# A DLRM tower on one core: the last chunk's feature interaction split at another column, with two samples in one late matmul

## The chip, the core and the metric

The kernel runs on one core of one Trainium2 chip. The metric is the device time of one execution in microseconds, the median of several runs. The profile is of one execution. Its engines are TensorE (PE, with PEld for its weight loads), VectorE (DVE), ScalarE (ACT), GpSimd (POOL) and SyncE (SP).

## What is computed

For each of 512 samples, 27 embedding rows of 128 numbers are taken from 27 tables. Their pairwise dot products (27 x 26 / 2 = 351) and 16 dense numbers go through three layers, 367 to 512 to 256 to 1. All numbers are fp32.

```python
e = jnp.stack([tbl_0[ids[:, 0]], ..., tbl_26[ids[:, 26]]], axis=1)
interactions = jnp.einsum('bnd,bmd->bnm', e, e)
i, j = jnp.triu_indices(27, k=1)
z = interactions[:, i, j]
h = jnp.concatenate([z, dense_ctx], axis=1)
h = jnp.maximum(h @ W_top1 + b_top1, 0.0)
h = jnp.maximum(h @ W_top2 + b_top2, 0.0)
y = h @ W_top3
```

## The kernel before

The 512 samples are four chunks of 128. Every engine has a program of its own, written out by hand; semaphores are all that ties them, and the order of the calls in each program is the order of the work.

**Embeddings.** Ten small tables are picked by one-hot matmuls on TensorE (`pick`, `pick_half`) for all chunks in the first 60 us. The other 17 are gathered row by row on POOL, one indirect DMA for a table and a chunk (68 in all), into `rows`, which has room for three chunks. Each chunk's 17 gathered tables are five groups of three or four. `transposes(n)` turns group n (five for a chunk, so 15 to 19 are chunk 3's) in PSUM `tp`, two banks by turns, and DVE or ACT copies it into `embT[128, sample, table]` (`transposed(n)`); `last_transposes` does the last group of chunk 3, whose copies are `end_out`.

**Interaction.** `gram(c, h, part)` multiplies, for each sample, its embeddings with themselves: 26 weight columns, 26 moving columns, and the product stands in one of four strips of 32 PSUM partitions of `wide`. A chunk has two halves h of 64 samples and each half two parts of 32. DVE takes the products of strips 0 and 1, ACT those of strips 2 and 3, into `pairs` (four tiles of 128 rows, the operand of layer 1) and into `stage` (the lowest ten columns, which SP moves into `pairs` by four DMAs a chunk, `move(c)`, line 325).

Chunk 3 is split, so that most of it needn't wait for the last gathers. The early part leaves out the last four columns (`LATE = F - 4`, so 22 weight and moving columns): `early_part` on DVE and ACT copies stage and then tiles 0 to 2. The late part, `late_gram`, is 128 matmuls of 26 weight columns and 4 moving columns, and `late_out` copies tile 3.

**Layers.** `layer1(c, ...)` makes four blocks of 128 outputs in the four banks of `acc`, each over four tiles; `h1_blocks` evacuates them, two on DVE and two on ACT. `layer2`, `h2_block`, `layer3` and `y_row` follow. `keep_busy` is matmuls with no use of their own, put where TensorE would stand idle.

In the profile a matmul in fp32 stands as two rows (a transpose as one); in the order of instructions further down it is counted as one.

## Time and profile before

| | us |
|---|---|
| median of 3 runs (range) | 124.46 (124.19 to 125.67) |
| profiled execution, its own time | 125.4 |
| its span, from first to last instruction | 123.5 |
| TensorE busy, 1822 rows | 106.0 (86%) |
| DVE busy | 71.8 (58%) |
| ACT busy | 53.6 (43%) |
| POOL busy | 71.4 (58%) |

The profiled execution's time has 1.9 us outside the span. TensorE's mean granted clock over the span is 0.945 of full speed. Busy shares are over the whole span, and the stages have different limits: up to some 60 us TensorE picks, and behind that it takes turns with the copies and the moves.

### The profile page before, as it was taken

What the parts mean: (1) busy time and instruction counts of PE and PEld (TensorE: products, weight loads), DVE (VectorE), ACT (ScalarE), POOL (GpSimd) and SP (SyncE); (2) the same over time, 40 slices, a digit from 0 to 9 for tenths busy, and PEclk for the clock granted to TensorE, in tenths of its full rate; (3) what the DMA queues carried; (4) which work ended last, traced back from release to release, by engine and by line L of the source; (5) the groups of instructions that cost most, each with busy time, mean ns of one, the idle gap of its engine ahead of it and who ended that gap; (6) DMA issues with size and microseconds to landing.
All of it is one profiled execution on the core that took longest, in us unless ns stands there. A gap on an engine that the chain in (4) does not pass through costs nothing.

```text
span 123.5 us, 4202 instructions
## 1 busy us (share of the span) xinstructions
PE 106.0 (86%) x1822; PEld 91.6 (74%) x1822; DVE 71.8 (58%) x174; ACT 53.6 (43%) x143; POOL 71.4 (58%) x75
## 2 busy tenths in 40 slices
PE   4999999999999899999989997988199754257993
PEld 4777877878879789988869976966199754157991
DVE  5079999999998973258378233098012457054022
ACT  4168216739349702089278303097111446044021
POOL 3878787797977887878787777777783000000000
PEclk9999999999999999999999999999977999955589
DMA  2894959376451396222121221212111000000000
GB/s 52 280 246 100 295 129 272 104 202 214 100 165 50 72 374 219 69 52 62 54 74 44 66 56 49 62 48 64 53 64 46 7 0 9 7 5 5 0 0 0
DMA packets 4929, 11.64 MB, mean 94 GB/s; under 512 B 2128, under 2 KB 2308, under 8 KB 4784
## 3 DMA queue, kind: packets, MB, share of 16 engines
q1 hardware_dynamic: 2736, 6.92, 18.6%
q0 software_dynamic: 2176, 4.46, 13.2%
q8 instruction: 14, 0.23, 0.7%
q14 instruction: 3, 0.02, 0.1%
HBM read 11.24 MB, written 0.00 MB: 91 GB/s over the span
## 4 chain that ended last, share of the span: by engine, by line
PE 71%; DVE 12%; issue 8%; SPq 4%; DMA 3%; ACT 1%; POOL 0%; POOLq 0%; DVEq 0%
PE acc L378 20%; PE acc L483 13%; PE acc L419 11%; PE wide L461 9%; DVE pairs L258 5%; PE tp L432 4%; SPq L325 4%; PE wide L370 3%; PE acc L523 3%; DMA pairs<-stage 3%; PE wide L474 3%; PE acc L538 2%; DVE stage L266 2%; DVE low L647 2%; PE acc L543 2%
## 5 line engine op out<-in xcount | busy, mean ns | idle before, releaser
L358 POOL DMA_INDIRECT rows<-in_tbl_dram,idx x68 | 70.6, 1039 | 21.7 <-issue 20.4
L637 DVE TENSOR_SCALAR onehot<-wanted,rownum 125x1024 fp32r<-125x1024 f32 x40 | 27.2, 746 | 4.1 <-ACT wanted L754 4.1
L258 DVE COPY pairs<-wide 26x64 f32<-26x64 f32 (+2 forms) x80 | 16.2, 203 | 16.2 <-PE wide L461 8.6
L258 ACT COPY pairs<-wide 26x64 f32<-26x64 f32 (+2 forms) x80 | 15.5, 194 | 14.9 <-PE wide L474 7.1
L483 PE MATMUL acc<-pairs,w_sb 128*128 128x128 f32 x128 | 19.6, 323 | 2.5 <-DMA pairs<-stage 2.5
L483 PEld LDWEIGHTS acc<-pairs,w_sb 128*128 128x128 f32 x128 | 18.7, 235 | 3.1 <-DMA pairs<-stage 3.0
L378 PE MATMUL acc<-onehot,high 125*128 125x512 f32 x48 | 19.2, 437 | 0.0
L419 PE MATMUL acc<-onehot,high 125*128 125x256 f32 x64 | 17.1, 303 | 0.5 <-DVE low L647 0.5
L378 PE MATMUL acc<-onehot,low 125*128 125x512 f32 x48 | 17.3, 391 | 0.0
L461 PE MATMUL wide<-embT 128*26 128x26 f32 (+1 forms) x1024 | 13.4, 190 | 3.6 <-issue 2.3
L748 ACT CAST high<-table 125x1024 fp32r<-125x1024 f32 x10 | 10.5, 1049 | 13.4 <-PE acc L378 8.5
L461 PEld LDWEIGHTS wide<-embT 128*26 128x26 f32 (+1 forms) x1024 | 11.0, 102 | 6.5 <-issue 5.0
L419 PE MATMUL acc<-onehot,low 125*128 125x256 f32 x64 | 15.9, 282 | 0.0
L419 PEld LDWEIGHTS acc<-onehot,high 125*128 125x128 f32 x64 | 12.1, 190 | 1.6 <-issue 1.0
L378 PEld LDWEIGHTS acc<-onehot,high 125*128 125x128 f32 x48 | 9.8, 211 | 3.4 <-issue 1.4
L419 PEld LDWEIGHTS acc<-onehot,low 125*128 125x128 f32 x64 | 12.2, 191 | 0.0
L647 DVE TENSOR_TENSOR low<-table,high 125x1024 fp32r<-125x1024 f32 x10 | 11.7, 1210 | 0.0
L432 PE MATMUL tp<-ident,rows 128*128 128x128 f32 x64 | 10.0, 283 | 0.9 <-DMA rows<-in_tbl_dram,idx 0.9
L378 PEld LDWEIGHTS acc<-onehot,low 125*128 125x128 f32 x48 | 9.2, 191 | 2.0
L795 ACT ACTIVATE h<-acc,b_sb 128x128 f32<-128x128 f32 x8 | 2.9, 368 | 16.8 <-PE acc L483 16.7
L674 DVE TENSOR_SCALAR h<-acc,b_sb 128x128 f32<-128x128 f32 x8 | 2.7, 350 | 12.7 <-PE acc L483 12.6
L246 DVE COPY embT<-tp 128x384 f32<-128x384 f32 (+1 forms) x8 | 4.8, 606 | 7.1 <-PE tp L432 7.1
(39 smaller groups left out, 92.4 us busy)
## 6 DMA issues: line engine op xcount, KB each, us to landing
table<-in_tbl_dram SPq DMA_DIRECT2D x10, 448.0 KB
rows<-in_tbl_dram,idx POOLq DMA_INDIRECT x68, 2.8
w_sb<-in_w_dram SPq DMA_DIRECT2D x1, 1024.0 KB, 4.8
table<-in_tbl_dram SPq DMA_DIRECT2D x10, 52.0 KB
w_sb<-in_w_dram SPq DMA_DIRECT2D x1, 512.0 KB, 6.4
pairs<-in_dense_dram SPq DMA_DIRECT2D x4, 8.0 KB
pairs<-stage SPq DMA_DIRECT2D x4, 4.5 KB
pairs<-stage SPq DMA_DIRECT2D x4, 9.0 KB
```

What stands on the lines that cost most here:

```text
L246: return copy(embT[:, c * P:(c + 1) * P, a:b], tp[:, n % 2, 0:b - a, :].rearrange("d t b -> d b t"))
L258: last = copy(pairs[QUAD * j:QUAD * j + rows_of.shape[0], c, tiles, b0:b0 + REGION], rows_of[:, :, j:j + QUADS * (tiles.stop - tiles.start ...
L325: sp.dma_start(pairs[at:at + u1, c, 0:u1 - u0, :], stage[0:u1, c % 2, u0:u1, :]).then_inc(s_moved[c % 2], 16)
L358: pool.indirect_dma_start(rows[:, c % ROWBUFS, t, :], None, gathered[t], bass.IndirectOffsetOnAxis(ap=idx[:, c, t:t + 1].bitcast(U32), axi ...
L378: return nc.tensor.matmul(acc[:, pick_bank(p, t), :], part[:, p % 2, t, k, :], onehot[:, (HOT[p] + k) % HOTBUFS, t, :], start=start, stop= ...
L419: last = nc.tensor.matmul(acc[:, pick_bank(p, t), cols], part[:, p % 2, t, k, :], onehot[:, (HOT[p] + k) % HOTBUFS, t, cols], start=(k == ...
L432: last = nc.tensor.transpose(tp[:, n % 2, t - a, :], rows[:, c % ROWBUFS, t - K, :], ident[:, :])
L461: last = nc.tensor.matmul(products(h, columns)[QUAD * s:QUAD * s + columns, g, :], of_sample(c, s, h * REGION + g, 0, columns), of_sample( ...
L483: last = nc.tensor.matmul(h1_bank(o), w1_sb[:, r, o * P:(o + 1) * P], pairs[:, c, r, :], start=(r == 0), stop=(r == TILES - 1))
L637: nc.vector.tensor_scalar(onehot[:, n % HOTBUFS, 0:WIDTH[p], :], wanted[:, p % 2, 0:WIDTH[p], :], rownum[:, k:k + 1], None, ALU.is_equal). ...
L647: nc.vector.tensor_tensor(low[:, p % 2, t, 0:k, :], table[:, i % TABLEBUFS, 0:k, :], high[:, p % 2, t, 0:k, :].bitcast(F32), ALU.subtract) ...
L748: nc.scalar.copy(high[:, p % 2, t, 0:k, :], table[:, i % TABLEBUFS, 0:k, :]).then_inc(s_high, 1)
```

## The change

The last chunk is split at another column, its late part is done by other matmuls, and work on TensorE, DVE and ACT stands in another order.

- `LATE = F - 8`: the early part has 18 columns and needs the first three of chunk 3's five groups; the late part has eight columns, which fill tiles 2 and 3.
- The groups of every chunk have 3, 3, 3, 4 and 4 tables (before 4, 3, 3, 3 and 4).
- `embT` has a pitch of 32 floats a sample instead of 27. The five at the end of each are set to zero by DVE, for chunk 3, at the start of the kernel.
- `late_gram` takes two neighbouring samples at once: 64 weight columns (two samples with their padding) and 16 moving columns (eight of either). Products of one sample with the other are left unread. There are 64 such matmuls instead of 128, in one bank.
- `late_out` copies one tile and one strip for 32 samples at a time: 16 copies on each engine, as before, of 32 instead of 16 elements. Layer 1 of chunk 3 takes tiles 0 and 1, then tile 2, then tile 3, each when its copies are done; two of its blocks accumulate in `tp` instead of `acc`.
- `rows` is a ring of 32 gathered rows for all chunks, so from gather 32 on POOL waits for the transposes of the row 32 earlier.

```diff
-    LATE = F - QUADS
+    LATE = F - QUADS * LATE_TILES
+    LATE_COLUMNS = F - LATE
+    GROUP_STARTS = [K + n for n in (0, 3, 6, 9, 13, 17)]
...
-        rows = sb("rows", [P, ROWBUFS, F - K, D])
+        rows = sb("rows", [P, ROWBUFS, D])
...
-        embT = sb("embT", [P, B, F])
+        embT = sb("embT", [P, B, QUAD])
...
+        def late_out(copy, r, strips):
+
+            count = F - 1 if r == TILES - 1 else MOVED
+            found = wide[:, 0, 0:BLOCKS * 2 * LATE_COLUMNS].rearrange("p (g u n) -> p g u n", u=2, n=LATE_COLUMNS)
             for s in strips:
-                rows_of = products(h, F - LATE)[QUAD * s:QUAD * s + F - 1]
-                last = columns_out(copy, c, h, s, rows_of, slice(TILES - 1, TILES))
+                b0 = s // 2 * 2 * BLOCKS + s % 2
+                for j in range(QUADS):
+                    last = copy(pairs[QUAD * j:QUAD * j + count, LASTC, r, b0:b0 + 2 * BLOCKS - 1:2],
+                                found[QUAD * s:QUAD * s + count, :, s % 2, QUADS * (r - TILES + LATE_TILES) + j])
...
+                        n = c * (F - K) + t - K
+                        if n >= ROWBUFS:
+                            pool.wait_ge(s_tp, groups_before(n - ROWBUFS))
...
+                for g in range(part * (BLOCKS // 2), (part + 1) * (BLOCKS // 2)):
+                    for u in range(QUADS // 2):
+                        last = nc.tensor.matmul(wide[2 * QUAD * u:2 * QUAD * (u + 1), 0,
+                                                     g * 2 * LATE_COLUMNS:(g + 1) * 2 * LATE_COLUMNS],
+                                                two_samples(u, g, 0, QUAD).rearrange("d o t -> d (o t)"),
+                                                two_samples(u, g, LATE, F), start=True, stop=True)
...
-            keep_busy(2, 6)
+            keep_busy(2, 8)
             transposes(17)
-            layer1(2, h1_order(2)[0:2])
-            transposes(18)
-            layer1(2, h1_order(2)[2:4])
             gram(3, 0, 0)
             gram(3, 0, 1)
+            layer1(2, h1_order(2)[0:2])
+            gram(3, 1, 0)
+            layer1(2, h1_order(2)[2:4])
+            transposes(18)
+            gram(3, 1, 1)
             layer2(2, (0, 1))
-            gram(3, 1, 0)
-            gram(3, 1, 1)
+            layer2(2, (2, 3))
             last_transposes()
-            layer2(2, (2, 3))
-            late_gram(0, 0)
-            late_gram(0, 1)
             layer3(2)
-            late_gram(1, 0)
-            late_gram(1, 1)
+            late_gram(0)
+            late_gram(1)
...
+            nc.vector.memset(embT[:, LASTC * P:B, F:QUAD], 0.0).then_inc(s_padded, 1)
...
-            early_part(0)
-            early_part(1)
+            early_stage(1)
             dve.wait_ge(s_tp, END + 1)
             end_out(nc.vector.tensor_copy, 0).then_inc(s_embend[0], 1)
             h2_block(2)
-            for h in range(REGIONS):
-                dve.wait_ge(s_lategram, h + 1)
-                late_out(nc.vector.tensor_copy, LASTC, h, (0, 1)).then_inc(s_late[0], 1)
-                if h == 0:
-                    y_row(2)
+            early_columns(1)
+            y_row(2)
+            late_part()
```

The two places where it moves most follow as instructions. On TensorE, from the matmuls that keep it busy to the last transposes, first before (`wide<-embT` is the interaction, `acc<-pairs,w_sb` layer 1, `acc<-h,w_sb` layer 2, `tp<-ident,rows` transposes):

```order
L512 MATMUL acc<-ident 128x128 x6
L432 MATMUL tp<-ident,rows 128x128 x3
L483 MATMUL acc<-pairs,w_sb 128x128 x8
L432 MATMUL tp<-ident,rows 128x128 x3
L483 MATMUL acc<-pairs,w_sb 128x128 x8
L461 MATMUL wide<-embT 22x22 x64
L523 MATMUL acc<-h,w_sb 128x128 x4
L461 MATMUL wide<-embT 22x22 x64
L442 MATMUL tp<-ident,rows 128x128 x4
L523 MATMUL acc<-h,w_sb 128x128 x4
```

and now, the same stretch of the changed kernel:

```order
L543 MATMUL acc<-ident 128x128 x8
L457 MATMUL tp<-ident,rows 128x128 x3
L486 MATMUL wide<-embT 18x18 x64
L512 MATMUL acc<-pairs,w_sb 128x128 x8
L486 MATMUL wide<-embT 18x18 x32
L512 MATMUL acc<-pairs,w_sb 128x128 x8
L457 MATMUL tp<-ident,rows 128x128 x4
L486 MATMUL wide<-embT 18x18 x32
L554 MATMUL acc<-h,w_sb 128x128 x8
L467 MATMUL tp<-ident,rows 128x128 x4
```

The first half of the early part has moved ahead of layer 1, the second half is spread over its blocks, and layer 2 stands in one piece.

On DVE, from the copies of chunk 3's early part to the end of its late part, before (`stage<-wide` and `pairs<-wide` are copies of products, `embT<-tp` of transposes):

```order
L266 COPY stage<-wide 10x10x16 x2
L258 COPY pairs<-wide 22x3x16 x8
L251 COPY embT<-tp 128x128x2
L679 TENSOR_SCALAR h<-acc,b_sb 128x128
L258 COPY pairs<-wide 26x16 x8
L684 COPY y_sb<-acc 1x128
L258 COPY pairs<-wide 26x16 x8
```

and now:

```order
L281 COPY stage<-wide 10x10x16 x2
L266 COPY embT<-tp 128x128x2
L717 TENSOR_SCALAR h<-acc,b_sb 128x128
L273 COPY pairs<-wide 18x2x16 x8
L722 COPY y_sb<-acc 1x128
L311 COPY pairs<-wide 22x32 x8
L311 COPY pairs<-wide 26x32 x8
```

The eight early copies of the second half have moved behind the copy of the last transposes and behind h2's.

## Rows read from the trace of the kernel before

**Rows 1.** The chain that ended last, 84 to 92 us: start, length, work

```profile
85.01 0.33 DVE stage L266
...
87.65 1.81 DMA pairs<-stage
...
89.50 2.63 PE acc L483 x16
```

**Rows 2.** Timeline, 95 us to the end: start, length, engine, line, work, idle before

```profile
95.23 1.17 PE L461 MATMUL wide<-embT 128*22 128x22 f32 x119
...
97.05 0.25 PE L461 MATMUL wide<-embT 128*22 128x22 f32 x9 [0.65 <-issue]
...
100.71 0.33 PE L461 MATMUL wide<-embT 128*22 128x22 f32 x18 [1.29 <-issue]
...
104.07 1.10 PE L474 MATMUL wide<-embT 128*26 128x4 f32 x95 [1.55 <-DVE embT L251]
...
107.57 0.40 PE L474 MATMUL wide<-embT 128*26 128x4 f32 x33 [2.40 <-issue]
...
111.85 0.64 PE L474 MATMUL wide<-embT 128*26 128x4 f32 x39 [1.99 <-issue]
...
112.43 6.54 PE L483 MATMUL acc<-pairs,w_sb 128*128 128x128 f32 x32
...
118.33 0.80 DVE L674 TENSOR_SCALAR h<-acc,b_sb 128x128 f32<-128x128 f32 x2 [4.35 <-PE acc L483]
...
120.62 0.35 DVE L679 TENSOR_SCALAR h<-acc,b_sb 128x128 f32<-128x128 f32 x1 [1.49 <-PE acc L523]
...
121.68 0.28 DVE L684 COPY y_sb<-acc 1x128 f32<-1x128 f32 x1 [0.71 <-PE acc L531]
```

**Rows 3.** DMA queues, 98.3-98.5 us, then 105.1-105.3 us: packets, MB, share

```profile
q8 instruction: 1, 0.02, 29.8%
...
q8 instruction: 1, 0.02, 29.9%
```

**Rows 4.** Windows: length, busy PE, PEld, DVE, ACT, POOL (instructions), clock, DMA share, GB/s

```profile
90.70:94.00 3.30, 3.30 (x18) 3.30 (x17) 0.91 (x2) 0.37 (x1) 2.57 (x3) 0.52 0.20 60
...
94.20:104.00 9.80, 6.38 (x286) 5.67 (x284) 5.30 (x23) 5.22 (x23) 0.00 (x0) 1.00 0.04 11
...
104.40:107.80 3.40, 0.98 (x104) 0.83 (x94) 0.00 (x0) 0.00 (x0) 0.00 (x0) 1.00 0.04 11
...
107.90:118.00 10.10, 8.11 (x169) 7.84 (x157) 2.94 (x17) 2.63 (x16) 0.00 (x0) 0.50 0.01 3
```

**Rows 5.** Timeline again, for prices, 71 to 109 us

```profile
71.83 3.84 PE L483 MATMUL acc<-pairs,w_sb 128*128 128x128 f32 x32 [0.27 <-DMA pairs<-stage]
...
86.75 0.55 PE L432 MATMUL tp<-ident,rows 128*128 128x128 f32 x3 [0.90 <-DMA rows<-in_tbl_dram,idx]
...
87.33 0.54 ACT L246 COPY embT<-tp 128x384 f32<-128x384 f32 x1 [1.52 <-PE tp L432]
...
98.02 1.69 DVE L258 COPY pairs<-wide 22x48 f32<-22x48 f32 x8
...
103.50 0.47 DVE L251 COPY embT<-tp 128x256 f32<-128x256 f32 x1
...
108.08 1.42 DVE L258 COPY pairs<-wide 26x16 f32<-26x16 f32 x8 [3.89 <-PE wide L474]
```

**Rows 6.** Timeline, first 5 us, and two places of the gathers

```profile
1.24 1.76 DVE L686 MEMSET pairs<- 128x2048 f32 x1 [1.24 <-PEq L889]
...
2.94 0.40 DVE L690 CAST ids_f<-ids_int 10x512 fp32r<-10x512 int32 x1
...
4.48 1.22 PE L370 MATMUL wide<-ids_f,chooser 10*128 10x512 f32 x2
...
35.20 0.93 PE L432 MATMUL tp<-ident,rows 128*128 128x128 f32 x7
...
60.49 0.94 POOL L358 DMA_INDIRECT rows<-in_tbl_dram,idx  x1 [0.30 <-issue]
```

More of the change, by code:

```diff
@@ L197, in h1_order, with h1_bank @@
             return (0, 1, 2, 3) if c % 2 == 0 else (2, 3, 0, 1)
-        def h1_bank(o):
-            return acc[:, o, 0:P]
+        def h1_bank(c, o):
+            return tp[:, o, 0, :] if c == LASTC and o < 2 else acc[:, o, 0:P]
         def h2_bank(c, o):
-            return h1_bank(h1_order(c)[o])
+            return h1_bank(c, h1_order(c)[o])
         def y_bank(c):
@@ L241, in of_sample, with row, groups_before @@
             return embT[:, sample(c, s, g):sample(c, s, g) + 1, a:b].rearrange("d o t -> d (o t)")
+        def row(c, t):
+            return rows[:, (c * (F - K) + t - K) % ROWBUFS, :]
+        def groups_before(n):
+            c, t = n // (F - K), n % (F - K) + K
+            return c * NG + sum(a <= t for a, b in GROUPS)
         def emb_out(copy, n):
@@ L353, in _ @@
             for c in range(CHUNKS):
-                if c == ROWBUFS:
-                    pool.wait_ge(s_tp, NG)
                 for q, (a, b) in enumerate(GROUPS):
-                    for t in range(a - K, b - K):
+                    for t in range(a, b):
+                        n = c * (F - K) + t - K
+                        if n >= ROWBUFS:
+                            pool.wait_ge(s_tp, groups_before(n - ROWBUFS))
                         pool.indirect_dma_start(
-                            rows[:, c % ROWBUFS, t, :], None, gathered[t],
-                            bass.IndirectOffsetOnAxis(ap=idx[:, c, t:t + 1].bitcast(U32), axis=0),
+                            row(c, t), None, gathered[t - K],
+                            bass.IndirectOffsetOnAxis(ap=idx[:, c, t - K:t - K + 1].bitcast(U32), axis=0),
                         ).then_inc(s_gath[c][q], 16)
@@ L465, in gram, with late_gram @@
                     last.then_inc(s_gram, 1)
-            def late_gram(h, part):
-                for e in range(2):
-                    pe.wait_ge(s_embend[e], 1)
-                    pe.wait_ge(s_pairs[e], REGIONS * LASTC + h + 1)
-                for g in range(part * (REGION // 2), (part + 1) * (REGION // 2)):
-                    for s in range(QUADS):
-                        last = nc.tensor.matmul(products(h, F - LATE)[QUAD * s:QUAD * s + F - 1, g, :],
-                                                of_sample(LASTC, s, h * REGION + g, 0, F - 1),
-                                                of_sample(LASTC, s, h * REGION + g, LATE, F), start=True, stop=True)
+            def late_gram(part):
+                if part == 0:
+                    pe.wait_ge(s_padded, 1)
+                    for e in range(2):
+                        pe.wait_ge(s_embend[e], 1)
+                        pe.wait_ge(s_emb[e], (END + 1 - e) // 2)
+                        pe.wait_ge(s_pairs[e], REGIONS * LASTC + 1)
+                for g in range(part * (BLOCKS // 2), (part + 1) * (BLOCKS // 2)):
[4 more added lines that the diff above has]
+                                                two_samples(u, g, LATE, F), start=True, stop=True)
                 if part == 1:
@@ L482, in layer1_tiles @@
                 for r in tiles:
-                    last = nc.tensor.matmul(h1_bank(o), w1_sb[:, r, o * P:(o + 1) * P], pairs[:, c, r, :],
+                    last = nc.tensor.matmul(h1_bank(c, o), w1_sb[:, r, o * P:(o + 1) * P], pairs[:, c, r, :],
                                             start=(r == 0), stop=(r == TILES - 1))
@@ L493, in bank_free @@
                 before = h1_order(c - 1)
-                if o == before[0]:
+                if c == LASTC and o < 2:
+                    pe.wait_ge(s_embend[o], 1)
+                elif o == before[0]:
                     pe.wait_ge(s_yout, c)
@@ L511, in keep_busy @@
                 for _ in range(times):
-                    nc.tensor.matmul(h1_bank(o), ident[:, :], ident[:, :], start=True, stop=True)
+                    nc.tensor.matmul(h1_bank(c, o), ident[:, :], ident[:, :], start=True, stop=True)
             def layer2(c, steps=range(OB1)):
@@ L667, in early_part, with early_columns, late_part @@
                     last.then_inc(s_stage[0], 1)
+            def early_columns(h):
                 early_out(nc.vector.tensor_copy, h, (0, 1)).then_inc(s_pairs[0], 1)
+            def late_part():
+                dve.wait_ge(s_lategram, 1)
+                for r in range(TILES - LATE_TILES, TILES):
+                    late_out(nc.vector.tensor_copy, r, (0, 1)).then_inc(s_late[0], 1)
             def h1_blocks(c, blocks):
@@ L788, in early_part, with early_columns, late_part @@
                     last.then_inc(s_stage[1], 1)
+            def early_columns(h):
                 early_out(nc.scalar.copy, h, (2, 3)).then_inc(s_pairs[1], 1)
+            def late_part():
+                act.wait_ge(s_lategram, 1)
+                for r in range(TILES - LATE_TILES, TILES):
+                    late_out(nc.scalar.copy, r, (2, 3)).then_inc(s_late[1], 1)
             def h1_blocks(c, blocks):
@@ L846, in _ @@
             h2_block(2)
-            for h in range(REGIONS):
-                act.wait_ge(s_lategram, h + 1)
-                late_out(nc.scalar.copy, LASTC, h, (2, 3)).then_inc(s_late[1], 1)
+            early_columns(1)
+            late_part()
             h1_blocks(LASTC, h1_order(LASTC))
```

66 lines of the change are left out of this document (38 added, 28 removed).

## The prediction

> **What bounds the kernel now.** I read the chain of waits first, then the timeline from 84 us to the end, then the DMA queues and the clock at the places where TensorE stood still. The chain shows that layer 1 of chunk 2 begins at 89.50, when the last of the four stage moves has landed (87.65 + 1.81 = 89.46) [rows 1]. From there to the end TensorE, its operands and its instructions are the path; gathers, SP and the two copying engines only matter where TensorE waits for them. So the change is priced on the 34 us behind 89.5.
>
> In that stretch the reader is to see three things in the timeline [rows 2]. First, a dense run of small matmuls stops for "issue" four times, before 97.05 (0.65 us), 100.71 (1.29), 107.57 (2.40) and 111.85 (1.99): 6.3 us in which nothing is waited for that has a semaphore. From 100.71 to the next stop stand 18 + 4 transposes + 8 of layer 2 + 95 = 125 rows. Shortly before a stop the queue for instructions moves one packet, at 98.3 to 98.5 and at 105.1 to 105.3 [rows 3], and both times TensorE goes on 2.4 us behind it. I read that as instructions arriving in blocks of about 126 matmul rows (a row has its weight load with it), the next block asked for within the present one. From the two packets, the request seems to go out some 36 rows into a block, and the block to be there about 3.5 us later (an estimate: 98.4 is 1.3 us behind the start of a block, 105.2 is 1.1 us behind the wait that ended at 104.07, and 2.4 us follow). Slow rows hide this, small ones don't.
>
> Second, the clock [rows 4]: 1.00 (2.4 GHz) from 94.2 to 104.0, where TensorE is busy 6.38 of 9.80 us, then 0.98 busy of 3.40 us, and behind that 0.50 (1.2 GHz) until 118; also 0.52 from 90.7 to 94.0, behind the idle wait for the moves. The last 32 rows of layer 1 take 6.54 us at the low level, where 32 like them took 3.84 at the high one [rows 2, 5]. Third, the late matmuls begin only at 104.07, because the engines copy eight 22x48 pieces (1.69 us) before they copy the last transposes (103.50) [rows 2, 5].
>
> **The change, part by part.** Durations are from the profiled execution (125.4 us, span 123.5, so 1.9 outside it; the median is 0.9 below).
>
> *The early part ahead of layer 1.* It now has 18 columns and needs three transpose groups, whose last row is gathered one gather sooner than in before, where that group's transposes (86.75) waited for it. Four more busy rows move the third group to about 86.3; it takes 0.55, its copy 0.54 [rows 5], so 128 rows may start at 87.45. Rows of 22 columns come every 9 ns (119 in 1.17, less the last one's own length) [rows 2], so they end at 88.6, 0.85 us before the moves land: the cost is nothing, the wait for the moves hides it. If that cover went, each us late would cost one.
>
> *Layer 1 of chunk 2 to layer 2.* From 89.5: 16 rows at 120 ns (3.84/32) [rows 5] are 1.9, 64 small rows 0.6, 16 rows 1.9, four transposes 0.5, 64 small rows 0.6: 95.0. Full clock is assumed here, since the 1.15 us of small rows fill the hole that came before 0.52 (otherwise +1.2: the first 16 took 2.63 instead of 1.9 [rows 1]). Counting blocks of 126 from the old stops puts borders 23 rows into the first half of the early part, 6 into the third quarter, 49 into the last, and some 87 rows into the late matmuls. Only the third may stop: asked for at about 91.8, there at 95.3, reached at 94.9: 0.4. So 95.4, where before reached the same state at about 101, with half-clock rows and two stops between.
>
> *To the late matmuls.* Layer 2, 16 rows at 120 ns: 97.4. Last transposes 0.5, the copies of them 0.47 [rows 5] and hand-overs: 98.45. DVE's copy of h2 and layer 3 take 1.06 (from 120.62 to the y copy at 121.68 in the tail of before [rows 2]): 99.5. The early columns of the second half no longer stand in front; they run on the copying engines while layer 3 and the late rows run on TensorE. Saved up to here: 104.07 - 99.5 = 4.6.
>
> *The late matmuls.* 256 rows become 128, with 64 weight columns and 16 moving columns. No row of before has this shape. From above: 128 columns and 128 moving take 120 ns a row, so 64 loaded one at a time take at most 60, 7.7 us in all. From below: 9 ns, 1.15 us. But 26 columns would by the same measure take 24 ns alone and come every 9 to 11.5 (95 rows in 1.10 [rows 2]), so narrow loads go side by side in the array. Two samples' columns take half of it (64 of 128 output partitions), so two at a time: 30 ns, 3.85 us, which I take, being nearest to how the 26-column rows behave. A border falls at row 87 (99.5 + 2.6 = 102.1) with its block there at about 102.4: 0.3. End: 103.7.
>
> *Late columns, layer 1, the end.* 16 copies of 32 elements on each engine. 26x16 took 178 ns each (1.42/8), 22x48 211 (1.69/8) [rows 5]: 195, so 1.55 for either tile: 105.3 and 106.85. The two early tiles (16 rows, 1.9) run to 105.6 and tile 2 (8 rows, 0.95) to 106.6, under the copies; the moves of chunk 3 need about 4.1 us (85.34 to 89.46 [rows 1]) from about 95.9, so they are there by 100. Tile 3: 107.8 at the full clock. Before, the last layer 1 row ended at 112.43 + 6.54 = 118.97, and the span 4.5 us later. I take 4.5: 112.3.
>
> *Costed at nothing.* The padding's memset is 640 elements a partition against 2048 in 1.76 us, so about 0.55; DVE's cast ends at 3.34 and TensorE wants it at 4.48 [rows 6], 1.1 us of cover. The ring of 32 gathered rows makes POOL wait for old transposes, with every later gather behind it: gather 41, at 60.49, needs a group transposed by 36.13 [rows 6], 24 us earlier, so it never waits while rows keep these times. Pitch 32 instead of 27 changes the strides of the copies into embT; no row shows that stride. I bound it at ±0.05 us a copy, with five on the path.
>
> Sum: 4.6 before the late rows, and 14.9 (104.07 to 118.97) becoming 8.3, so 6.6 behind: 11.2 off 123.5, 112.3, with 1.9 outside it 114.2, less 0.9 for the median: **113.3 us**.
>
> **A rule that speaks against it.** The rows show 26-column loads every 9 to 11.5 ns [rows 2]. The Trainium skill, "TensorE: Matmul & The Clock Gate", section "LDWEIGHTS (loading the stationary operand)", says that a load's time goes with its columns alone, columns / 1.2 in ns. By that figure 128 loads of 64 are 6.8 us against 5.5 us for 256 of 26, an estimate from the page, and wider loads would be a loss. The trace does not agree that loads add up so: 95 rows of 26 stand in 1.10 us. What it bears out is that the loads of separate strips overlap; whether those of two 64-column halves do, no run here shows. The first rival is that rule at work in this kernel.
>
> **Rivals.**
> *Wide loads go one at a time.* 128 rows at 60 ns end at 107.2 instead of 103.7; the stop in them vanishes. For it: each load covers two strips. Against it: the 26-column rows. 113.3 + 3.5 = 116.8 us.
>
> *The clock falls at the end.* Thin moving columns and the stop make the late stretch look idle, as after 104.4. Then layer 1 runs at 204 ns a row (6.54/32): 16 rows of the late tiles x 84 ns are 1.4, the early tiles push them by another 0.9, and late rows and layer 2 lose about 1.5 as estimate: +3.8, 117.1 us. For it: before the fall at 107.9 TensorE was busy 0.98 of 3.40 us, and the late stretch is again thin. Against it: the stretch that stayed at 1.00 had 6.38 of 9.80 [rows 4], and the changed one should have more.
>
> *Slower than before.* Both at once, by one mechanism: wide loads in single file keep the moving side idle, the clock is halved from layer 2 of chunk 2 on, and the loads slow with it. At 102 ns a row (half of 204) the late matmuls take 13.1 from 100.6, layer 1 all its 6.5 behind them, the end 5.3: a span of 125.5, 2.0 over before, 126.5 us. It decides from about 87 ns a row on. Against it: 26-column late rows kept about 13 to 16 ns at half clock (39 in 0.64 [rows 2]).
>
> *The early part doesn't get ahead.* Should the gathers slip by over 0.85 us, it holds up layer 1; one gather (1.25 us, as POOL's rows lie apart) costs 0.4: 113.7, inside the forecast.
>
> **How the numbers follow.** Forecast 113.3, chance 0.57, its own range 111 to 115.3; single-file loads 0.15 (116.8); low clock at the end 0.20 (117.1); slower 0.03 (126.5); others 0.05. The range is 110.7 to 118.0: the low end for rows that come faster than 30 ns and no stops, the high one past both middle rivals with some 0.9 above the dearer; some 0.85 lies in it. A measurement here tells about 2% from no change, 122.0 to 126.9: faster than that 0.94, within it 0.05, slower 0.01.
>
> **What would show it.** Small rows of 18 columns ending before layer 1 of chunk 2 starts near 89.5; late rows every 30 ns, starting near 99.5; at most 1 us of stops for issue behind 89.5 instead of 6.3; a clock of 1.00 from 90 to the end; two groups of eight late copies of about 1.55 us; layer 1's last row near 108. The forecast is wrong if late rows take 60 ns, if the clock reads 0.5 after 104, or if stops for issue return at other places.

## The result, and the profile after

The changed kernel takes 117.7 us (median of 4 runs, 117.17 to 118.54) against 125.06 for the kernel before in the same session: a ratio of 0.944, interval 0.933 to 0.955. A second set of runs gave 118.68 against 124.06 (0.954, 0.948 to 0.961). Medians are over all executions; a ratio compares only those close to the fastest of their kernel, so it is not the quotient of the two medians. The changed kernel is faster, by 5.4 to 7.4 us and not by the 11.2 forecast: 117.7 lies outside the 111 to 115.3 that the forecast gave itself and at the upper end of the whole range, 110.7 to 118.0. The profiled execution took 118.54, its span 116.7.

The chain of waits of the changed kernel, 87 to 97 us (start, length, work), which answers to [rows 1]:

```profile
87.07 0.71 SPq L349
...
89.37 3.68 DMA pairs<-stage
...
93.09 3.54 PE acc L512 x16
```

Chunk 2's layer 1 still waits for the last of the four moves, but that lands at 93.05, not at 89.46 as in before. SP issues the first move 1.71 us later (87.07; in before 85.36), each issue takes it some 0.75 us as before, and the last one needs 3.68 us to land instead of 1.81. (A landing is counted here from the start of the move's own issue to its semaphore.)

TensorE's timeline of the changed kernel, which answers to [rows 2] (L486 with 18 columns is the early part, L512 layer 1, L502 the late matmuls), and one row of DVE:

```profile
87.64 0.52 PE L457 MATMUL tp<-ident,rows 128*128 128x128 f32 x3 [0.45 <-ACT embT L261]
88.88 2.84 PE L486 MATMUL wide<-embT 128*18 128x18 f32 x128 [0.72 <-issue]
93.09 3.54 PE L512 MATMUL acc<-pairs,w_sb 128*128 128x128 f32 x16 [1.37 <-DMA pairs<-stage]
96.56 0.70 PE L486 MATMUL wide<-embT 128*18 128x18 f32 x64
97.20 2.05 PE L512 MATMUL acc<-pairs,w_sb 128*128 128x128 f32 x16
...
103.90 3.91 PE L502 MATMUL wide<-embT 128*64 128x16 f32 x128
...
107.86 3.17 DVE L311 COPY pairs<-wide 22x32 f32<-22x32 f32 x16 [2.77 <-PE wide L502]
...
111.63 0.61 PE L512 MATMUL tp<-pairs,w_sb 128*128 128x128 f32 x4
```

Three things are to be seen. The 128 early rows take 2.84 us, where the 64 behind them take 0.70. The first 16 rows of layer 1 take 3.54 us and the second 16, the same work, 2.05. And behind 93.09 no row waits for "issue" any more, where the kernel before lost 6.3 us to it.

Windows of the changed kernel (columns as in [rows 4]): the clock is 0.55 in the stretch of the slow 16 rows, and 1.00 in the late matmuls.

```profile
92.60:96.40 3.80, 3.31 (x16) 3.31 (x16) 1.94 (x10) 1.49 (x9) 1.81 (x2) 0.55 0.22 56
104.00:108.00 4.00, 4.00 (x130) 3.97 (x131) 1.16 (x6) 1.03 (x6) 0.00 (x0) 1.00 0.04 8
```

DMA queues of the changed kernel, 90.4 to 90.6 us and then 92.0 to 92.3 (packets, MB, share of 16 engines' time):

```profile
q8 instruction: 1, 0.02, 38.6%
...
q1 hardware_dynamic: 2, 0.00, 1.9%
```

The first is a block of instructions, below called an instruction packet: 38.6% of 0.2 us of 16 engines are 1.2 us of one DMA engine. The second are the last two packets of the moves. All the other packets of the fourth move run from 90.7 to 91.0; these two come 1.2 us later (92.16 and 92.21), and with them the landing.

**Where the 4.4 us went** (span 116.7 against the forecast 112.3): layer 1 of chunk 2 starts at 93.09 and not at 89.5 (+3.6), its first 16 rows take 3.54 and not 1.9 (+1.6), and what follows them takes 20.1 instead of 20.9 (-0.8). From layer 1's start to the end the change took the stretch from 34.0 (123.5 - 89.5) to 23.6 us, 10.4 off; 3.6 were lost ahead of it.

### The profile page after: what moved, and what is told of

The parts are those of the page before. It is cut to its first block, busy times and chain, and to the rows that moved or that the text cites. A ratio compares the mean times of both kernels' runs of the same rounds, so it can differ in the third digit from the quotient of the medians.

```text
span 116.7 us, 3951 instructions
## 1 busy us (share of the span) xinstructions
PE 106.6 (91%) x1698; PEld 91.3 (78%) x1698; DVE 72.8 (62%) x175; ACT 52.4 (45%) x143; POOL 72.2 (62%) x75
## 4 chain that ended last, share of the span: by engine, by line
PE 80%; DVE 9%; DMA 3%; issue 3%; SPq 2%; ACT 1%; POOL 1%; POOLq 0%; DVEq 0%
PE acc L403 21%; PE acc L512 12%; PE acc L444 11%; PE wide L486 10%; PE acc L554 6%; PE tp L457 5%; PE wide L395 4%; PE wide L502 3%; DMA pairs<-stage 3%; DVE pairs L311 3%; PE acc L569 3%; DVE low L678 2%; SPq L349 2%; PE acc L574 2%; PE acc L562 2%
## 5 line engine op out<-in xcount | busy, mean ns | idle before, releaser
L383 POOL DMA_INDIRECT rows<-in_tbl_dram,idx x68 | 71.4, 1050 | 21.7 <-issue 19.8
L668 DVE TENSOR_SCALAR onehot<-wanted,rownum 125x1024 fp32r<-125x1024 f32 x40 | 27.2, 745 | 4.1 <-ACT wanted L792 4.0
L273 DVE COPY pairs<-wide 26x64 f32<-26x64 f32 (+1 forms) x64 | 13.3, 208 | 9.9 <-PE wide L486 6.0
L403 PE MATMUL acc<-onehot,low 125*128 125x512 f32 x48 | 18.2, 413 | 0.0
L486 PE MATMUL wide<-embT 128*26 128x26 f32 (+1 forms) x1024 | 15.2, 189 | 3.0 <-issue 1.1
L486 PEld LDWEIGHTS wide<-embT 128*26 128x26 f32 (+1 forms) x1024 | 12.0, 101 | 6.8 <-issue 5.0
L512 PE MATMUL acc<-pairs,w_sb 128*128 128x128 f32 x112 | 15.7, 299 | 1.8 <-DMA pairs<-stage 1.4
L512 PEld LDWEIGHTS acc<-pairs,w_sb 128*128 128x128 f32 x112 | 14.5, 210 | 2.4 <-DMA pairs<-stage 1.8
L273 ACT COPY pairs<-wide 26x64 f32<-26x64 f32 (+1 forms) x64 | 12.7, 198 | 8.4 <-PE wide L486 7.6
L457 PEld LDWEIGHTS tp<-ident,rows 128*128 128x128 f32 x64 | 7.4, 141 | 1.3 <-issue 0.8
L554 PE MATMUL acc<-h,w_sb 128*128 128x128 f32 x64 | 8.3, 281 | 0.0
```

The costliest lines, as they stand in the source:

```text
L273: last = copy(pairs[QUAD * j:QUAD * j + rows_of.shape[0], c, tiles, b0:b0 + REGION], rows_of[:, :, j:j + QUADS * (tiles.stop - tiles.start ...
L383: pool.indirect_dma_start(row(c, t), None, gathered[t - K], bass.IndirectOffsetOnAxis(ap=idx[:, c, t - K:t - K + 1].bitcast(U32), axis=0), ...
L403: return nc.tensor.matmul(acc[:, pick_bank(p, t), :], part[:, p % 2, t, k, :], onehot[:, (HOT[p] + k) % HOTBUFS, t, :], start=start, stop= ...
L457: last = nc.tensor.transpose(tp[:, n % 2, t - a, :], row(c, t), ident[:, :])
L486: last = nc.tensor.matmul(products(h, columns)[QUAD * s:QUAD * s + columns, g, :], of_sample(c, s, h * REGION + g, 0, columns), of_sample( ...
L512: last = nc.tensor.matmul(h1_bank(c, o), w1_sb[:, r, o * P:(o + 1) * P], pairs[:, c, r, :], start=(r == 0), stop=(r == TILES - 1))
```

## The experiments

Medians are set against the kernel before in the same session (124.1 to 125.1).

### The early rows behind layer 1's first half

```diff
             transposes(17)
+            layer1(2, h1_order(2)[0:2])
             gram(3, 0, 0)
             gram(3, 0, 1)
-            layer1(2, h1_order(2)[0:2])
```

DVE and ACT take their blocks of layer 1 ahead of the early copies, accordingly.

> The changed kernel with one part undone: the first half of the early part (128 small rows) stands behind the first two blocks of chunk 2's layer 1, and DVE and ACT take the blocks' outputs first. In the changed kernel those rows took 2.84 us instead of the 1.15 forecast, the last stage move of chunk 2 took 3.68 us to land instead of 1.81, and the 16 layer 1 rows behind it ran at half clock (3.54 us). Theory A (the rows and the moves slow each other): the moves land in 1.8 to 2.0 us again, layer 1 starts 1.7 us sooner, the rows take 1.2 us, but stand on the path; time within 1 us of the changed kernel. Theory B (the landing and the slow rows are chance, or come from the gathers): the landing may be anything from 1.8 to 3.7 us whatever the order; the kernel is slower than the changed one by about 1.2 us, the small rows that nothing hides any more.

119.83 us, ratio 0.960 (0.951 to 0.970), 2.1 us above the changed kernel's 117.7. The chain:

```profile
89.16 2.06 DMA pairs<-stage
```

and the timeline:

```profile
91.27 2.73 PE L512 MATMUL acc<-pairs,w_sb 128*128 128x128 f32 x16 [3.31 <-DMA pairs<-stage]
93.93 2.21 PE L486 MATMUL wide<-embT 128*18 128x18 f32 x192
...
106.42 2.33 PE L502 MATMUL wide<-embT 128*64 128x16 f32 x40 [0.68 <-issue]
```

The move lands in 2.06 us, and 192 early rows take 2.21 us (11.5 ns each) behind the moves' flight; with the early part at this place neither the long landing nor the slow rows came. What this order gains there it loses further on: the late rows stop for 0.68 us, the last 40 of them and the layer 1 rows behind come at half clock.

### Matmuls that fill the hole

```diff
             gram(3, 0, 1)
+            keep_busy(2, 6)
             layer1(2, h1_order(2)[0:2])
```

> The changed kernel with six more matmuls of no use (12 rows, about 1.4 us) between the first half of the early part and chunk 2's layer 1, where TensorE stood idle for 1.4 us ahead of 16 rows at half clock. If that idle time is what halved the clock: the clock stays 1.00 from 93 to 96, the 16 rows take 2.0 us instead of 3.5 and the kernel is 1 to 1.6 us faster than the changed one. If the clock falls for another reason (the small rows count for little): the 16 rows still take 3.5 us and the time is within 0.3 us of the changed kernel, or slower where the added rows run past the landing.

117.19 us, 0.941 (0.933 to 0.948): the 1 to 1.6 us that were expected over the changed kernel (117.7) did not come. The landing is as long as it was, by the chain:

```profile
88.95 3.87 DMA pairs<-stage
```

and the first 16 rows are at full clock, by the timeline:

```profile
92.86 2.05 PE L512 MATMUL acc<-pairs,w_sb 128*128 128x128 f32 x16
```

The half clock costs 1.5 us there; about 0.9 of it is lost again further on, where here the clock falls in the late matmuls (they take 4.21 us, and 8 rows of layer 1 at 106.33 take 2.08 instead of 1.16): from layer 1's start to the end 23.0 us against 23.6.

### One sample to a late matmul

```diff
-                    for u in range(QUADS // 2):
...
-                                                two_samples(u, g, 0, QUAD).rearrange("d o t -> d (o t)"),
-                                                two_samples(u, g, LATE, F), start=True, stop=True)
+                    for s in range(QUADS):
...
+                                                of_sample(LASTC, s, g, 0, F - 1),
+                                                of_sample(LASTC, s, g, LATE, F), start=True, stop=True)
```

The late copies take their strips accordingly.

> The changed kernel with one part undone: the late part takes one sample in a matmul, 26 weight columns and 8 moving columns, 256 rows instead of 128, copied by as many copies of as many elements. If the worth of two samples is in the instruction blocks: the late rows come every 9 to 12 ns, 2.6 us, but one or two stops for issue of 2 to 2.4 us come back, so the late stretch takes 5 to 7 us instead of 3.9 and the kernel is 1 to 3 us slower than the changed one. If the stops do not come back: 2.6 us, so 1.3 us faster. The clock may fall behind the stops, at 2 to 3 us more.

116.92 us, 0.936 (0.925 to 0.946). By the timeline, the 256 rows need 4.76 us with a stop, 128 two-sample rows 3.91:

```profile
91.28 2.05 PE L512 MATMUL acc<-pairs,w_sb 128*128 128x128 f32 x16
...
100.70 2.25 PE L502 MATMUL wide<-embT 128*26 128x8 f32 x216
104.96 0.50 PE L502 MATMUL wide<-embT 128*26 128x8 f32 x40 [2.00 <-issue]
```

Row for row the wide matmuls are the dearer ones (3.91 us against 2.75 without the stop); they win by half the instructions. The median shows no gain of theirs: in this profile, with the same early part, the moves had landed by 91.28 and layer 1 started 1.8 us sooner than in the changed kernel. That was the clue for the next runs: its instruction packet came at 90.2, too, but all 20 packets of the last move passed between 90.5 and 90.8.

### The kernel before with the pitch, the padding and the ring

```diff
-ROWBUFS = 3
+ROWBUFS = 32
...
-        embT = sb("embT", [P, B, F])
+        embT = sb("embT", [P, B, QUAD])
...
+            nc.vector.memset(embT[:, LASTC * P:B, F:QUAD], 0.0)
```

> The kernel before with only what was costed at nothing: embT at pitch 32 with the padding's memset, and the ring of 32 gathered rows with its waits on POOL. If they cost nothing, as forecast: the time of before within 0.6 us, and chunk 2's moves issued near 85.3 us. If the pitch or the ring is what put the changed kernel 1.7 us behind at that place (87.05): 1 to 2 us slower than before, with slower copies into embT or waits on POOL to show for it.

125.21 us against 125.01: no difference, so "costed at nothing" holds for the time. The moves were issued from 86.08, not near 85.3. The last one landed in 2.55 us, with no instruction packet between 82.9 and 92.3, as the chain shows:

```profile
88.38 2.55 DMA pairs<-stage
```

### Without chunk 3's gathers

```diff
-            for c in range(CHUNKS):
+            for c in range(LASTC):
```

TensorE's waits for them go as well; chunk 3 is computed from old rows.

> The changed kernel without the 17 gathers of chunk 3 (its transposes take rows that the ring still holds), so no gather is in flight behind about 75 us. Theory C (the gathers slow the small rows and hold up the moves): the 128 rows ahead of layer 1 take 1.2 us instead of 2.8 and the last move of chunk 2 lands in 1.8 us. Theory D (an instruction packet does: it takes one of the 16 DMA engines for over 1 us): the rows stay at 2.4 to 2.8 us, and the landing is 1.8 to 2.1 or 3.7 us, the latter only when the packet is on its way between 89 and 91 us.

The timeline:

```profile
87.71 1.43 PE L486 MATMUL wide<-embT 128*18 128x18 f32 x128 [0.72 <-issue]
91.75 3.44 PE L512 MATMUL acc<-pairs,w_sb 128*128 128x128 f32 x16 [2.61 <-DMA pairs<-stage]
```

and the chain:

```profile
88.12 3.59 DMA pairs<-stage
```

and the DMA queues, 89.2 to 89.4 us and then 90.6 to 90.8 (columns as above):

```profile
q8 instruction: 1, 0.02, 43.3%
...
q1 hardware_dynamic: 2, 0.00, 3.4%
```

118.52 us in one run. The early rows halve (1.43 us), so the gathers in flight slow them; the landing stays at 3.59, with an instruction packet at 89.25 and again two packets some 1.0 us behind the others. So it isn't the gathers that make the landing long. The instruction packet takes 1.39 us (43.3% of 0.2 us of 16 engines), until 90.63, and the two late packets come at 90.62 and 90.69.

### Instruction blocks moved by 50 rows

```diff
+            for _ in range(25):
+                nc.tensor.matmul(acc[0:1, 0, 0:1], ident[:, 0:1], ident[:, 0:1], start=True, stop=True)
             pe.wait_ge(s_chooser, 1)
```

> The changed kernel with 25 one-column matmuls (50 rows, under 1 us, in TensorE's wait at the start), which move every border between instruction blocks 50 rows forward in the program, so that no packet of instructions is asked for between chunk 2's last transposes and layer 1. Theory D: the last move of chunk 2 lands in 1.8 to 2.1 us in every look, no straggler packet, layer 1 starts at the end of the small rows, the time is 0.5 to 1.5 us below the changed kernel; if block borders also are what slows the small rows, these take 1.2 to 1.5 us and it is 2 us. Theory B (chance): the same time as the changed kernel within 0.5 us.

122.3 us, from 117.61 to 123.35, so no ratio is drawn from it. The count of blocks holds within some rows: a stop came behind row 102 of the early part, 126 rows behind the stop before it, where by 23 - 50 + 126 it had to come behind row 99; and TensorE went on 2.5 us behind the packet (92.1), as the timeline shows:

```profile
94.58 0.42 PE L486 MATMUL wide<-embT 128*18 128x18 f32 x26 [1.84 <-issue]
```

But the shift was chosen badly: the request fell into the early part itself, and the landing can't be read behind the stop. The packets can: an instruction packet was under way from 92.1 to 93.2, all 20 packets of the last move passed between 92.3 and 92.5, and none was held.

### Without chunk 2's moves

```diff
-                move(c)
+                if c != 2:
+                    move(c)
```

Layer 1 of chunk 2 waits for the copies alone, and lacks what the moves bring.

> The changed kernel without the four stage moves of chunk 2 (45 of its products a sample are left out; layer 1 waits for the copies instead). Theory A (rows and moves slow each other): the 128 small rows take 1.2 us. Theory D, or any in which the moves are only the victim: they take 2.4 to 2.8 us as before. Layer 1 of chunk 2 then starts at the end of the small rows.

The timeline:

```profile
88.46 1.62 PE L487 MATMUL wide<-embT 128*18 128x18 f32 x128 [0.82 <-issue]
90.01 2.05 PE L513 MATMUL acc<-pairs,w_sb 128*128 128x128 f32 x16
```

116.21 us in one run, span 114.4. Early rows need 1.62 us without moves, 1.43 without gathers, 2.5 to 2.9 with both. Without a hole, layer 1 starts at full clock. From its start to the end 24.4 us pass, as the late rows stop for 0.68 us and the clock falls at the end: the most that the moves' landing can give is some 3 us, less what comes back there.

### The borders of instruction blocks, moved out of the moves' flight

```diff
-            for _ in range(WARM_AGAIN):
-                nc.tensor.matmul(acc[:, 0, 0:P], ident[:, :], ident[:, :], start=True, stop=True)
+            for _ in range(40):
+                nc.tensor.matmul(acc[0:1, 0, 0:1], ident[:, 0:1], ident[:, 0:1], start=True, stop=True)
```

> The changed kernel with its second warm-up (8 rows of 128 columns) replaced by 80 rows of one column: 72 rows more on TensorE, so the borders of the instruction blocks fall 72 rows earlier in the program. By the count from the changed kernel's profile (border at row 23 of the early part's first half) one falls at row 77 of it, the block behind it is asked for some 13 rows ahead of it, and the next at its row 113. Theory one (an instruction packet in the flight of chunk 2's moves holds up one of their transfers): the packets come at about 86.5 and behind 91, none inside the last move's flight, so that move lands in 1.8 to 2.6 us instead of 3.7; layer 1 of chunk 2 then starts within 0.5 us of the end of the early rows, at full clock (16 rows in about 2.05 us instead of 3.5), and the span is 1.5 to 3 us shorter than 116.7: 113.7 to 115.2, median some 115. Rival (the last move is slow because the early rows of TensorE or the gathers run beside it, and the packet is an accident): landing stays at 3.5 or more, layer 1 at half clock, the time at 117.7 within 0.7.

The packets came at 86.8 and 92.3, as counted. The timeline:

```profile
81.45 0.25 PE L486 MATMUL wide<-embT 128*26 128x26 f32 x7 [1.57 <-issue]
...
85.11 0.31 PE L486 MATMUL wide<-embT 128*26 128x26 f32 x16 [0.70 <-issue]
...
92.98 2.05 PE L512 MATMUL acc<-pairs,w_sb 128*128 128x128 f32 x16 [0.30 <-DMA pairs<-stage]
```

and the chain:

```profile
90.30 2.64 DMA pairs<-stage
```

The landing falls to 2.64 us, with no stragglers (the 20 packets run from 92.0 to 92.3, behind a burst of gather packets), and the clock holds. The profile's span is 115.2, 1.5 less than the changed kernel's. But the median is 117.58 us (115.96 to 120.84), 0.938 (0.929 to 0.947) against 0.944, no gain that is clear of the spread: the borders now stop chunk 2's interaction for 1.57 and 0.70 us, and the moves are issued 0.9 us later (88.00). The short landing came as expected; most of what it gave was lost at another place.

### The kernel before, with a packet put into the flight

```diff
             transposes(17)
+            for _ in range(55):
+                nc.tensor.matmul(acc[0:1, 0, 0:1], ident[:, 0:1], ident[:, 0:1], start=True, stop=True)
             layer1(2, h1_order(2)[0:2])
```

> The kernel before with 110 rows of one column on TensorE between the last transposes of chunk 3's first half and the wait for chunk 2's moves: the borders of instruction blocks move 110 rows, and by the count one lies 82 rows ahead of layer 1 of chunk 2, with the request for the next block some 46 rows ahead of it, at about 87.5 to 88. Theory one (a packet in the flight of the moves holds one transfer up): with a packet at 87.7 to 89.4 the last move lands in about 3 to 3.7 us instead of 1.81 (1.8 if the packet comes later than 89.4, or falls to a DMA engine that has no transfer of that move). Rival (small rows on TensorE beside the moves slow them, packet or not): 2.5 or more whether a packet comes or not. Rival (only the changed kernel's moves are slow): 1.8 to 2. By all of them the one-column rows take about 1.2 us in the wait for the moves and cost nothing themselves; layer 1's first 16 rows 1.9 to 2.1 at full clock if the hole ahead of them is short, else 2.6 to 3.4.

124.72 us in one run. The packet came at 88.96 and took its engine 0.9 us, until 89.88. Layer 1 started at 90.70, right behind the one-column rows (26 ns each, not 11), so the last move, issued at about 88.4 (2.3 us behind the first, as in the changed kernel), landed within 2.3 us; its packets ran from 89.7 to 89.9. The timeline:

```profile
87.89 2.89 PE L604 MATMUL acc<-ident 128*1 128x1 f32 x110
90.70 3.78 PE L483 MATMUL acc<-pairs,w_sb 128*128 128x128 f32 x16
```

So an instruction packet in the flight isn't enough: here it was through when the last of the move's packets passed (89.88). That fits the account, but isn't the landing of 3 to 3.7 us that was looked for. And the clock fell though TensorE had rows until 90.70.

### The fourth tile first

```diff
-            layer1(2, h1_order(2)[0:2])
+            layer1_last_tile(2)
+            layer1_moved_tiles(2, h1_order(2)[0:2])
             gram(3, 1, 0)
-            layer1(2, h1_order(2)[2:4])
+            layer1_moved_tiles(2, h1_order(2)[2:4])
```

The first new function issues tile 3 of all four blocks and doesn't wait for the moves, the second waits and issues tiles 0 to 2 on top of it.

> The changed kernel, with chunk 2's layer 1 summed in another order: for all four output blocks the matmul of the fourth tile of products (to which no move writes) is issued behind the early part's first half and ahead of the wait for the moves; the three tiles that the moves complete follow behind the wait. Theory (the shortfall is the wait for the last move behind the early rows, and the half clock that follows the hole): 8 of the 32 rows run in the hole (0.95 us), the landing stays where it was (3.7 us behind the last issue), the hole shrinks from 1.35 to some 0.4 us, and the 24 rows left run at full clock (12 in about 1.5 us): layer 1 and with it the end come 1.0 + 1.5 = 2.5 us earlier, span about 114.2, median about 115.2. Rival (the half clock is not tied to the hole but to the time since the start or to the small early rows): only the 0.95 us, span about 115.7, the first rows behind the wait at twice the time of the last.

115.76 us (115.07 to 116.51), 0.946 (0.935 to 0.957). In this profile the wait for the moves is gone, but not the half clock, which came with no hole ahead of it. Timeline and windows:

```profile
90.07 2.02 PE L544 MATMUL acc<-pairs,w_sb 128*128 128x128 f32 x8
91.89 2.31 PE L552 MATMUL acc<-pairs,w_sb 128*128 128x128 f32 x12
```

```profile
88.60:90.10 1.50, 1.21 (x54) 0.90 (x54) 0.00 (x0) 0.00 (x0) 1.20 (x2) 1.00 0.23 56
90.10:91.00 0.90, 0.90 (x7) 0.90 (x5) 0.46 (x2) 0.47 (x2) 0.60 (x2) 0.53 0.35 78
```

### The last move from ScalarE's queue

```diff
             transposed(15)
...
+            act.dma_start(pairs[at:at + u1, c, 0:u1 - u0, :], stage[0:u1, c % 2, u0:u1, :]).then_inc(s_moved[c % 2], 16)
             transposed(17)
```

This comes on top of the fourth tile first; SP issues three, and ScalarE waits for both engines' copies before its one.

> The same as the kernel with the fourth tile first, and the last of chunk 2's four moves issued by ScalarE between its two copies of transposed embeddings (where it waits 0.7 us) instead of by SyncE behind three others. Theory (each issue takes SyncE some 0.75 us, so the last landing is 0.75 us later for every move ahead of it): last issue at about 88.6 instead of 89.37, landing at 90.4 to 91.7 (a burst of gather packets can hold the packets some 0.3 us, an instruction packet one DMA engine about 1 us), so that layer 1 goes on behind the fourth tile's rows without a hole: 0.4 us less than with the fourth tile alone, span about 113.8, median some 114.8. Rival (the landing hangs on the gathers' bursts and the instruction packet, not on the order of the issues): landing near 93 as before, and the time of the kernel with the fourth tile first. Rival on the other side: the issue on ScalarE holds the second copy of transposed embeddings up by more than its slack, the early rows start some 0.5 us later, and the two cancel.

116.46 us (115.46 to 117.77), 0.950 (0.936 to 0.964). The last move's packets passed from 88.0 to 88.2 and those of the other three by 89.5, ahead of the instruction packet at 90.3; and the early rows took 1.77 us, through half of which no move was in the queues. The timeline:

```profile
88.70 1.77 PE L486 MATMUL wide<-embT 128*18 128x18 f32 x128 [1.28 <-issue]
90.41 1.16 PE L544 MATMUL acc<-pairs,w_sb 128*128 128x128 f32 x8
...
103.38 1.46 PE L502 MATMUL wide<-embT 128*64 128x16 f32 x40 [0.41 <-issue]
104.77 2.08 PE L512 MATMUL acc<-pairs,w_sb 128*128 128x128 f32 x8
```

The wait is gone, but the issue held ScalarE's second copy up (the rows start 1.28 us behind the transposes instead of 0.72), and the late rows reach a border sooner: a stop of 0.41 us, and half clock behind it. No gain over the fourth tile alone.

### The changed kernel and the fourth tile first, side by side

> The changed kernel once more, unaltered, beside the one with the fourth tile first, on one chip. If what its profile showed belongs to the order of the instructions: chunk 2's moves issued at 86 to 87.1, an instruction packet 3.2 to 3.6 us behind the first issue, two straggling packets of the last move some 1.3 us behind the others, landing 3.5 to 3.9 us behind the last issue, early rows 2.5 to 2.9 us, 16 rows of layer 1 behind them in 3.3 to 3.6 us at half clock; time 117 to 118. If it was chance: landing near 2 us, or full clock, and 115 to 116.

> The kernel with the fourth tile first, once more beside the changed kernel. If the rows that run in the hole are worth what the profiles say (0.95 us, and 1.5 us more where the clock holds), its median is 1 to 2.5 us below that of the changed kernel in the same call. If the clock falls in half of the executions, 1 to 1.7. If the difference of the medians taken on two chips was chance: within 0.5.

118.68 us (117.4 to 120.7) against 115.62 (115.09 to 117.01), ratios to before 0.954 (0.948 to 0.961) and 0.934 (0.929 to 0.940). The chain of the changed kernel, once more:

```profile
89.53 3.48 DMA pairs<-stage
```

and its timeline:

```profile
93.06 3.68 PE L512 MATMUL acc<-pairs,w_sb 128*128 128x128 f32 x16 [1.19 <-DMA pairs<-stage]
```

The chain of the one with the fourth tile first, and its timeline:

```profile
89.03 3.53 DMA pairs<-stage
```

```profile
91.29 1.16 PE L544 MATMUL acc<-pairs,w_sb 128*128 128x128 f32 x8
92.61 1.60 PE L552 MATMUL acc<-pairs,w_sb 128*128 128x128 f32 x12 [0.16 <-DMA pairs<-stage]
```

The changed kernel's long landing came again: instruction packet at 90.2, two packets of the move at 92.1 to 92.2. (It isn't fixed by the order alone: with one sample to a late matmul the instructions are the same up to there, and the landing was short.) Its time, 118.68, is above the 117 to 118 expected. With the fourth tile first the landing is as long, but 8 rows run in the hole and the clock holds: from the first issue of the moves to the end 27.2 us (113.9 - 86.7) against 29.6 (116.8 - 87.2), 2.4 less, where 2.5 was expected. The medians differ by 3.1, more than the 1 to 2.5 expected. It is the fastest version here.

## Why the prediction went wrong, step by step

**The step that failed** is "The early part ahead of layer 1 ... the cost is nothing, the wait for the moves hides it". It took the landing at 89.46 from before as fixed, and laid the rows beneath it. Three things in it were off.

*When the moves are issued* (+1.7). 1.0 of it was there at the first transposes already (17.80 before, 18.78 after); two executions of one kernel, the fourth tile first, had 17.18 and 18.43, so that is what one execution differs from another. The other 0.7 arises behind it: 67.6 us from the first transposes to the issue in before, 68.3 in both profiles of the changed kernel, 67.4 without chunk 3's gathers. Its cause stays open; the kernel before with pitch, padding and ring has 68.0, so some of it may be theirs.

*How long the last one flies* (+1.9). No term stood for this. Set out by run: no instruction packet between the last issue and the packets of the move, 1.81 [rows 1], 2.06 (early rows behind), 2.55 (pitch, padding and ring) and 2.64 us (borders moved); a packet there, 3.68 and 3.48 (the changed kernel, twice), 3.87 (filled hole), 3.59 (no gathers) and 3.53 (fourth tile first, second profile), each time with two of the move's packets 1.0 to 1.5 us behind the rest; the first profile of the fourth tile first has such a pair too (90.6). In three runs with a packet there none of the move's packets came late: with one sample to a late matmul and with the blocks moved by 50 rows it was under way as they passed, and in the kernel before it was through in time.

In the changed kernel TensorE's instructions run on during the flight, since early rows stand there; in before TensorE stood still. That this is why a block is asked for just then is an inference, which two runs bear out: none came when the early rows stood behind layer 1, and one came (88.96) when rows were put into the hole of the kernel before. The trace does not name the engine of a packet, but its times tie the two together. Without gathers the instruction packet ends at 90.63 and the first late packet of the move starts at 90.62. In the five profiles with gathers the late packet starts 0.42 or 0.43 us behind that end (changed kernel: 91.73 and 92.16), and each time a gather's packet of 0.44 us starts as the instruction packet ends. So the late packets stood in line behind the instruction packet; where one was under way and none was late, it most likely fell on an engine that carried nothing of the move. The Trainium skill, "DMA: Bandwidth & Descriptors", section "Queues, rings and completion order", says that each DMA engine takes its queues in turn and finishes a packet before it goes on; the trace agrees: instruction packet, gather packet and move packet follow one another without a gap.

*The early rows themselves* (2.84 instead of 1.15). Gathers and moves in flight slow them: 1.43 without the one, 1.62 without the other, 11.5 ns a row behind the flight (1.5 for 128). The forecast's 9 ns were read at 95.23, when the gathers were over; beside gathers the kernel before took 14.6 ns a row of 26 columns, as its timeline shows:

```profile
80.76 1.87 PE L461 MATMUL wide<-embT 128*26 128x26 f32 x128
```

As the early rows end at 91.7, 1.3 us ahead of the landing, this did not set the time. Why transfers slow small matmuls is open.

**"Full clock is assumed here"** was wrong by 1.6 (the prediction's own price was 1.2, though the row that it gives for it, 2.63 instead of 1.9, makes 0.7). The hole that it expected to be filled was there again, 1.37 us long. In the six profiles in which TensorE stood idle right ahead of layer 1, for 1.19 to 3.32 us, the first 16 rows ran at half clock, wholly or in part (2.63 to 3.68 us). Where rows ran up to it, it started at full clock in five profiles (filled hole, one sample, no moves, last move from ScalarE, fourth tile first again), with 0.30 us of wait in a sixth, but in two not (the 110 rows of one column; the first profile of the fourth tile first, whose repeat held the clock with the same instructions). So a filled hole helps, but is no guarantee, and what decides is open.

**What held.** Late rows: 3.91 us for 128, 30 ns each forecast, and no single file. Here the Trainium skill's rule that was set against it ("TensorE: Matmul & The Clock Gate", section "LDWEIGHTS (loading the stationary operand)") doesn't give the pace: 64 columns would by it take 53 ns a load, one load after the other, and the rows come every 30.5 ns or less. The small stop in them (0.3) and the one of 0.4 ahead did not come. Late copies: 16 in 3.17 us, 198 ns each for 195. From the last row of layer 1 (112.24) to the end 4.5 us, as forecast. The stops for issue, 6.3 us, are gone, and a count by blocks of 126 rows put the borders right, to within a few rows, in two later kernels. Padding, ring and pitch cost nothing that the time of one run shows. The clock did not fall at the end in either profile of the changed kernel, but it did in seven variants. There the stretch from the last late row to the end took 9.4 to 10.4 us instead of 8.9, most of the slow rows lying under the late copies, and the late rows themselves lost up to 1.2 us more. Together that is 0.9 to 2.5 us in the six of them that have two-sample rows: that rival was over-priced at 3.8.

## What to carry to other kernels

Work put into a wait isn't free just because the wait is long enough: look at what the waited-for transfer shares with it (here instruction blocks and gathers on the same DMA engines), and price the landing by the slowest of its kind in the trace, not by the one row at that place. Where a layer sums over tiles, take those that need no transfer first: it fills the hole with work that counts, and no landing time has to be guessed. With matmuls of some 10 ns, count instructions as well as rows: fewer, dearer ones took 3.91 us here where the many cheap ones took 4.76 with a stop for the next block, though the median of the one run on it did not show the difference.

## What was not expected of the hardware

- A block of instructions occupied one DMA engine for 0.9 to 1.5 us (28.7% to 45.5% of 0.2 us of 16 engines), and a move of which two packets stood behind it landed in 3.48 to 3.87 us instead of 1.81 to 2.64.
- 128 small rows took 1.43 us without gathers in flight and 2.5 to 2.9 with gathers and moves, with pauses of 0.2 to 0.3 us from one row's start to the next that no semaphore explains.
- A matmul of one column took 26 ns a row (110 in 2.89 us; 80 in 2.14 at the start of the kernel with moved borders), more than one of 26 columns (216 in 2.25). The one-column rows all write the same PSUM partition, the others go round four strips; whether that is why, no run shows.
- A move issued by ScalarE stood 1.55 us as an issue, against some 0.75 on SP (one run).
